# Per-stage weights for the placement of the deformable tiles in a four-block convolution kernel

## What was changed

The weight of every step is multiplied by a factor of its stage before `plan()` uses it: 1.2 for A and B, 1.0 for C, 0.82 for L, 1.2 for D and 0.88 for F. A stage whose factor is above the average gets more tiles between its steps. The steps and the tiles themselves stay as they are, apart from which tiles are whole, which follows from where they fall.

```diff
+DENSITY = (1.2, 1.2, 1.0, 0.82, 1.2, 0.88)
+
+
 def plan():
 
-    steps = sequence()
+    steps = [(s, P, k, w * DENSITY[s]) for s, P, k, w in sequence()]
     clock, starts = 0.0, []
     for s, P, k, w in steps:
         clock += w
```

## The program it belongs to

```python
x = x + _L0_conv_ref(_gn(x), ...)   # linear, three depthwise convolutions (3, 5, 7), gates, layer norm, linear
x = x + _L1_conv_ref(_gn(x), ...)   # layer norm, linear, relu(a) * b, linear, both with fp8-rounded operands
x = x + _L2_conv_ref(_gn(x), ...)   # 7x7 depthwise by FFT, sigmoid gates, log-space scan, linear
x = x + _L3_conv_ref(_gn(x), ...)   # deformable 3x3 convolution
# inside _L3_conv_ref, for 9 taps of every pixel:
val = gather(y0i, x0i) * ((1 - wy) * (1 - wx))[..., None] + gather(y0i, x0i + 1) * ((1 - wy) * wx)[..., None] \
    + gather(y0i + 1, x0i) * (wy * (1 - wx))[..., None] + gather(y0i + 1, x0i + 1) * (wy * wx)[..., None]
out = jnp.einsum('bhwkc,kcf->bhwf', val, kernel.reshape(KK, C, F))
```

## Baseline

| | before |
|---|---|
| time, median of 3 runs | 4973.92 us (4962.27 to 4975.84) |
| profiled execution | 4968.15 us, span 4966.4 us |
| busy: TensorE, VectorE, ScalarE, GpSimd | 3192.0, 3011.2, 1727.0, 2780.9 us |
| gathers' DMA queue (q0) | 23.5% of 16 engines' span |
| weighing, line 2353 / adding pairs, line 2360 | 1367 / 1460 ns each |
| instructions of the weighing, line 2353 | 576, two for each of 288 tiles |
| weight of a group of four, stages A, B, C, L, D, F | 124, 152, 181, 287, 212, 255 (sum 1211) |

### Its profile

One profiled execution on the slowest core, in us unless ns is written; L12 is line 12 of the kernel. 1 busy time (PEld: TensorE's weight loads), 2 busy tenths in 40 slices (PEclk: granted clock), 3 DMA queues, 4 the chain that ended last, 5 costly groups with the idle time before them and its releaser, 6 DMA issues. The chain is left out here.

```text
span 4966.4 us, 97529 instructions
## 1 busy us (share of the span) xinstructions
PE 3192.0 (64%) x41758; PEld 2817.3 (57%) x41758; DVE 3011.2 (61%) x4028; ACT 1727.0 (35%) x3260; POOL 2780.9 (56%) x2614
## 2 busy tenths in 40 slices
PE   4984436679855577679755567579754655555644
PEld 3973235569744466569644466469743644444544
DVE  4346744565678776665678766665676566456322
ACT  1123435722334345522334346422232443232300
POOL 1000000375666666675665676677777777677676
PEclk9876666589877776779877766779877767677666
DMA  7740166568733486669723576559736664665643
GB/s 180 142 82 20 32 128 173 146 157 195 158 99 109 131 208 190 172 158 200 161 83 111 144 203 194 162 148 214 169 115 180 188 172 129 204 158 149 178 122 95
DMA packets 777699, 739.74 MB, mean 149 GB/s; under 512 B 575351, under 2 KB 677143, under 8 KB 772239
## 3 DMA queue, kind: packets, MB, share of 16 engines
q1 hardware_dynamic: 652851, 393.60, 34.1%
q0 software_dynamic: 124416, 339.90, 23.5%
HBM read 611.85 MB, written 138.36 MB: 151 GB/s over the span
## 5 line engine op out<-in xcount | busy, mean ns | idle before, releaser
L2291 POOL DMA_INDIRECT e_gb<-corner_table,e_idx x2592 | 2766.3, 1067 | 2165.3 <-DMA e_cws<-cw_all 959.3
L2353 DVE TENSOR_TENSOR e_vw<-e_gb,e_pc 128x1024 f32<-128x1024 f32 x576 | 772.1, 1367 | 604.8 <-DMA e_gb<-corner_table,e_idx 586.1
L2319 PE MATMUL e_pv<-shifts,e_vw 128*128 128x128 f32 x3160 | 578.9, 352 | 193.7 <-DVE e_vw L2360 99.1
L2319 PEld LDWEIGHTS e_pv<-shifts,e_vw 128*128 128x128 f32 x3160 | 490.8, 184 | 222.3 <-DVE e_vw L2360 102.4
L555 PE MATMUL e_pw<-wk,e_vt 128*64 128x64 f32 (+1 forms) x2880 | 294.1, 266 | 406.7 <-DVE e_xr L2371 213.9
L555 PEld LDWEIGHTS e_pw<-wk,e_vt 128*64 128x64 f32 (+1 forms) x2880 | 250.7, 175 | 463.4 <-issue 241.5
L2329 ACT ACTIVATE e_vt<-e_pv 128x512 f32<-128x512 f32 x288 | 186.9, 649 | 630.2 <-PE e_pw L2319 629.3
L569 PE MATMUL b_p<-b_x,b_tt 100*100 100x96 f32 x4096 | 374.5, 250 | 2.3 <-ACT b_x L883 1.3
L569 PEld LDWEIGHTS b_p<-b_x,b_tt 100*100 100x100 f32 x4096 | 369.0, 169 | 2.8 <-DMA b_tt<-zl_copies 2.0
L2086 ACT ACTIVATE f_xall<-f_p 64x384 f32<-64x384 f32 (+2 forms) x320 | 301.7, 1056 | 16.4 <-PE f_p L1981 13.8
L556 PE MATMUL e_pw<-wk,e_vt 128*64 128x64 f32 (+1 forms) x2880 | 295.4, 267 | 0.0
(11 more groups left out here) (311 smaller groups left out, 7306.1 us busy)
## 6 DMA issues: line engine op xcount, KB each, us to landing
e_gb<-corner_table,e_idx POOLq DMA_INDIRECT x2592
d_px<-x_halo SPq DMA_DIRECT2D x32, 1152.0 KB
corner_table<-f_xn SPq DMA_DIRECT2D x128, 288.0 KB
b_tt<-zl_copies SPq DMA_DIRECT2D x128, 273.0 KB
f_xall<-xpad SPq DMA_DIRECT2D x12, 2400.0 KB
b_tt<-zl_copies SPq DMA_DIRECT2D x128, 195.0 KB
d_wd<-wd_rows SPq DMA_DIRECT2D x10, 1890.0 KB
x_halo<-d_xo SPq DMA_DIRECT2D x128, 144.0 KB
```

What stands on the lines that cost most here:

```text
L2291: nc.gpsimd.indirect_dma_start(self.gb[k][:, 4 * q:4 * q + 4, :].rearrange("p a c -> p (a c)"), None, T.table[m], off)\
L2319: last = nc.tensor.matmul(dst, vw[:, a, 2 * q:2 * q + nq, :].rearrange("p k c -> p (k c)"), T.ident[:, :], start=(a == 0), stop=(a == n - ...
L2353: v.tensor_tensor(dst, self.gb[k][:, 4 * k0:4 * k1, :].rearrange("p (k a) c -> p k a c", a=4), bc(w, [128, k1 - k0, 4, C], 3), ALU.mult).t ...
```

## Measured

Slower: a run takes 0.6% more time than it did.

| | before | changed |
|---|---|---|
| time, median (7 runs each) | 4973.92 us (4962.27 to 4983.32) | 5002.46 us (4995.56 to 5011.0) |
| ratio to before, 95% interval | 1 | 1.006 [1.0047, 1.0074] |
| span of the profiled execution | 4966.4 us | 5000.7 us |

What follows compares the result with a forecast made beforehand. Each stage had its own limit: TensorE in B, VectorE in L, DMA in D. Gains in L and F cancelled costs in A, B and D to 0.0 us per group, giving 4972 us, range 4915 to 5035.

Steps and rivals of the forecast that it cites:

- a sum of zero: Per group, tiles leaving L and F give back 8.7 and 5.0 us; B, A and D pay 3.7, 3.0 and 7.0.
- in stages with room: Whole tiles leaving L, about three a group, get a 1.46 us VectorE addition each where there is room; no cost counted.
- The prices of the moved tiles: Per tile: 2.7 us in L, 4.2 in F, at most 2.2 in B; in D 4.05 us of gathers.
- the forecast's 2.2 us: In B the stage's own matmuls take 120.0 of 140 us, leaving at most 2.2 us for each of nine tiles.
- a price of 4.2 us: In F a tile takes 4.2 us of VectorE with added pairs; 5 of 8.4 us counted, as VectorE is busy 28.03 of 40.
- what its load promised: In L a tile is two weighings of 1367 ns, 2.7 us; 3.2 fewer tiles give back about 8.7 us a group.
- strongest way to slower: In D two buffers don't cover three-tile bursts behind the step of weight 38; 69 us less L's gain, about 5020 us.

## Looking back

### Why the prediction was right or wrong

The forecast was 4972 us and no change, as a sum of zero; the kernel took 5002.46 us, slower by 28.5 us. The time lies within the stated range, but the kernel became slower by more than the noise where no change was forecast.

**The main cause of the outcome is that eleven tiles stopped being whole.** A tile in the linear stage has its four corners added by TensorE; in the other stages of a full group VectorE adds pairs first. Thinning the linear stage moved eleven tiles out of that rule (96 of the 288 tiles are whole in place of 107, and VectorE makes 192 additions in place of 181). With the changed order kept and just these eleven whole again the kernel took 4978.02 us, 1.0007 [0.9993, 1.0021] of before: 24 of the 28 us came back.

**The step that failed** is the forecast's sentence on the whole tiles that leave the linear stage L: that their additions of 1.46 us fall "in stages with room" for them, which put them into the sum at nothing. The count, about three in each group, was near (eleven in three groups). The price was not: 2.2 us for each, from 24 us over eleven. It was confirmed with the densities out of play: eleven more whole tiles in the third (C) and the depthwise (D) stage of the kernel before made it faster by 26 us, 2.4 us each. Why the price is above the 1.36 us that the instruction lasts undisturbed is argued, not shown: a VectorE that is busy for 24 to 30 of 40 us in D has room on average, but the addition sits in one in-order queue between a gather that lands late and the stage's own next instruction, and the transposes of the tile wait for it. With two additions less in a depthwise stage the idle time before the weighing there fell from 23.6 to 7.0 us, but the stage became only 2 us shorter, so that idle time isn't the price. The Trainium skill, "TensorE: Matmul & The Clock Gate", in the table at its head, describes the queues of ScalarE, VectorE and GpSimd as strictly first in, first out; the timeline of the changed kernel with the factors of A and B put back to 1.0 agrees: D's own VectorE work stood behind an instruction that waited 17.61 us for a gather.

**The prices of the moved tiles were too small on both sides.** By the lengths of the stages in three groups, the moves cost 43 us in A, 25 us in B and 46 us in D, where the sum had 9, 11 and 21 us; they gave back 50 us in F and 13 us in L, where it had 15 and 26 us. These lengths hold the additions too; with the eleven tiles whole again A, B and D cost 36, 25 and 35 us, and F and L gave back 51 and 15 us. In that run the time came out 3 us above before, near the zero that the forecast had for the moves. That was luck and not its terms: in its profiled execution the stages were 32 us longer in sum, and 21 us were gained ahead of them and behind them, which the forecast didn't have. For B, the forecast's 2.2 us was worked out as what the stage's own matmuls leave of the time, divided by the tiles. Measured, two more tiles (60 more matmuls) keep TensorE busy for 8.0 us more over the stage, 4.0 us each. The two rows are the first B, in the kernel before and in the changed one:

```profile
1126.70:1287.50 160.80, 153.93 (x1785) 150.08 (x1786) 93.65 (x135) 35.66 (x79) 96.21 (x92) 0.97 0.90 200
```

```profile
1121.10:1291.00 169.90, 161.94 (x1845) 157.61 (x1847) 101.53 (x141) 36.33 (x81) 110.11 (x104) 0.94 0.93 206
```

The granted clock is a little lower over the stage as well, 0.94 after 0.97, so a part of the 8.0 us can be the clock; the two weren't separated. In A a tile more costs 6 to 9 us in this pair. That could be what it occupies on VectorE (4.1 us) and TensorE together, if A hides neither; this reading wasn't tried by itself, and in other runs one tile more in an A cost anything from 1 to 13 us. In F each tile less was worth about 7 us, where the forecast had counted 2.5 us of a price of 4.2 us.

**L did not give back what its load promised, here.** Eleven tiles fewer shortened it by 13 us, 1.2 us each, not 2.7 us. Two of the eleven still ran during L, behind the first step of D that stands among L's steps, which makes it 1.4 us for each of the nine that left. VectorE's share in the first L stayed the same, 246.07 of 308.6 us after 253.04 of 314.2. With L alone thinned, eight fewer gave 34 us, and with L alone denser, seven more cost 47 us. So the price in L isn't one number, and why it was so low in this change stays open.

**Whether the densities as such are bad** is settled only in part. With the additions taken out the change is neutral. Thinning L alone (factor 0.82, all others 1.0) was faster by 19 us, although it loses eight whole tiles too, with its gain in the last parts. So the loss of whole tiles isn't a law for every density; it is what turned this one from neutral to slower. That the slowdown isn't an accident of where the tiles fell is shown: shifted by half a spacing, the kernels without and with the densities took 4939.73 and 4968.83 us, 29 us apart again. Eight whole tiles are lost in that pair as well; what it would be without that loss wasn't measured.

**The forecast's strongest way to slower** named a burst of three tiles in D, behind its step of weight 38, that the two gather buffers don't cover, with a whole gather of wait for each added tile. In the change itself the first two full groups kept two tiles behind that step, and the wait for gathers in the first D rose only from 23.5 to 30.1 us. In the third group the burst went from three tiles to four, and that D is the one that grew most, by 24 us. With the factors of A and B put back, which sent five more tiles to D and made a burst of three, the wait was 53.2 us, the three D were 62 us longer than in the changed kernel, and the whole took 5025.97 us. The mechanism is real; in the change itself it was only touched, and not at the 69 us that the forecast had for it.

### What to carry to other kernels

When interleaved work is moved between stages, ask what form it takes in the new place: a rule tied to the stage (here who adds the corners) moves with it and can cost more than the move. Price a piece of work by how much a stage grows when a piece is added, not by the engine's average room, since here eleven instructions of 1.4 us cost 2.2 to 2.4 us each. And before a density or an order is judged by one run, shift the whole pattern by half a spacing: here that alone moved the time by 36 us, more than the change; only the same distance at two shifts made it a finding. Watch for bursts longer than the number of buffers.

### What the runs showed of the hardware

The pair addition on VectorE (128x1152, both inputs in SBUF) has one length in most of its executions and a long tail. The trace by line in the kernel before (min/median/max in ns):

```profile
L2360 DVE TENSOR_TENSOR e_vw<-e_vw x181: 1357/1358/3420, 948.2 to 4481.4; 128x1152 f32<-128x1152 f32 x181
```

Its mean in the first D was 2142 ns over eleven, against 1359 ns over nine in the first B (1140 to 1280 us), where GpSimd issues gathers too:

```profile
L2291 POOL DMA_INDIRECT e_gb<-corner_table,e_idx x76 | 81.9, 1078 | 60.0 <-DVE e_vw L2353 39.6 <-issue 20.4
...
L2360 DVE TENSOR_TENSOR e_vw<-e_vw 128x1152 f32<-128x1152 f32 x9 | 12.2, 1359 | 0.3
```

The Trainium skill, "SBUF — State Buffer", in its section "SBUF: two separate sides", says that a VectorE instruction with two SBUF inputs and a GpSimd one that reads SBUF lock the same port pair against each other for a whole instruction. The tail up to 3420 ns would fit that, but the nine undisturbed additions in B beside 76 gathers aren't explained by it, and no run here separates it.
